# Scores and row maxima of two attentions computed one group ahead of their exponentials

## The chip, the cores and the metric

The kernel runs on one core of a Trainium2 chip. The metric is the device time of one execution in microseconds (us). Engines are named as the profile names them: PE is TensorE (matmuls; PEld is its weight loads), ACT is ScalarE, DVE is VectorE, POOL is GpSimd, SP is SyncE, which here issues DMAs.

## The reference

For each of 8 sequences of 128 tokens and 128 channels (float32 throughout):

```python
x = x + attn(cond(x, itok_2))        # cond: shared and picked experts; attn: 16 heads of 64, no mask
x = x + ffn(cond2(x, itok_8))        # cond2: adapter, layer norm; ffn: causal attention, 16 heads of 8, then MoE

scores = einsum('bqhd,bkhd->bhqk', q, k) * SCALE
attn   = softmax(scores, axis=-1)
out    = einsum('bhqk,bkhd->bqhd', attn, v) @ Wo + bo
# in ffn
x = x + attention(layernorm(x, ln1_w), c_attn_w, c_proj_w)      # causal
x = x + moe_mlp(layernorm(x, ln2_w), router_w, w1, w2)          # 8 experts, 2 of them weighted
```

## The kernel before

Each engine has its own program, written out by hand; semaphores order them. After a prologue (shared and picked experts of `cond`) all engines run a loop of 14 steps (`n_steps`), a software pipeline over the batch: at step s the first attention's projections are made for batch s+1 (`pn`), its scores and softmax for batch s (`n1`), its values and output for batch s-1 (`c1`), the adapter and second projection for s-2 (`a`), the second attention's scores and softmax for s-4 (`n2`), its values for s-5 (`c2`), the router for s-6 (`r`). The MoE matmuls (`moe_in`, `moe_out`) fill places from step 7 on, and a part of them follows the loop.

The 16 heads are taken in 4 groups of 4, one for each slot g of a step. For a group of attention t (0 or 1) the stages are: PE scores (`score1`, L628, into the two banks of `pair`; `score2`, L711 and L714, into bank 4, or from batch 4 on into banks 3 and 4 in turn), DVE row maxima (`rowmax`, L1130 and L1134), ACT exponentials (`exponentials`, L938, four heads, one activation each), DVE reciprocals of the sums (`inverse`, L1139), POOL normalisation (`normalise`, L429); and one step later PE transposes (`transpose_probs`, L646), ACT evacuation (`evac_probs`, L948), PE values (`values1` L661, `values2` L726). `score1` has one buffer: the scores of a group wait until the exponentials of the group before have read theirs (`free_scores`). `score2` has one buffer up to `both_from` (group 16, counting groups over batches), two after it.

Other work in the queues around these: on PE `project` (L610, L613), `output1` (L670), the adapter's small matmuls, `project2`; on ACT the evacuation of q and v (L954, L961), the adapter's relu (L1000) and the gelus (L967); on DVE `evac_k` (L1146), `evac_o` (L1153, which `values1` of group 2 and `output1` wait for), the adapter and layer norm arithmetic (L1273, `variance`, `standardise` L1161, L1251, L1252, L1279, which `y_transpose` L692 waits for) and `combine` (L1091, L1093). The transposes of both attentions share one bank until group 24 of the first, so each waits for the other's `evac_probs`.

The operands of `score2` are made on POOL (`split`) at the end of the adapter's step, written to DRAM by SP and read back rearranged in `pack` (L367 to L377) at the start of the next step.

## Time and profile before

| | us |
|---|---|
| median of 3 runs | 353.82 (352.95 to 355.62) |
| the profiled execution, its own time | 352.2 |
| its span, first to last instruction | 350.3 |
| PE busy in the span | 321.9 |
| ACT busy | 192.6 |
| DVE busy | 192.2 |
| POOL busy | 124.6 |

The granted clock of PE was 0.999 of full speed over the span. The profiled execution's own time is 1.9 us above its span and 1.6 us below the median. Steps in the trace are counted here from the first transposes of each: step 0 begins at 71.2 us, step 1 at 92.2, step 2 at 113.3, step 3 at 133.5, step 4 at 151.4, step 5 at 172.2, step 6 at 195.7, step 7 at 220.2, step 8 at 244.5, step 9 at 266.1, step 10 at 285.0, step 11 at 299.6 and step 12 at 315.5.

### The profile page before, as it was taken

The numbers are of one execution on the slowest core, as the hardware profiler recorded it, in microseconds if no ns is written. First come the engines' busy times: TensorE is split into PE (matmuls) and PEld (weight loads), VectorE is DVE, ScalarE is ACT, GpSimd is POOL, SyncE is SP. The second block draws the span as 40 slices with busy tenths as digits, with TensorE's granted clock in tenths as the row PEclk, the third lists the DMA queues.
The fourth block names the chain that finished last, engine by engine and source line by source line (L and its number), as shares of the span: only waits on it lengthen the run. The fifth ranks groups of instructions, "written<-read, shape, count | busy, mean of one in ns | idle before, by whom it ended". The sixth has DMA issues, their size and how long they took to land.

```text
span 350.3 us, 7516 instructions
## 1 busy us (share of the span) xinstructions
PE 321.9 (92%) x2508; PEld 246.5 (70%) x2524; DVE 192.2 (55%) x590; ACT 192.6 (55%) x689; POOL 124.6 (36%) x174
## 2 busy tenths in 40 slices
PE   8999999999999789998999999879998799989896
PEld 6457856665797667776776777558687686768786
DVE  1811234523234685758458476586774886654563
ACT  2222123253653646558597586795857769874132
POOL 2100200011222144436645546567444574243130
PEclk9999999999999999999999999999999999999999
DMA  4996560520006011413051140220502223000000
GB/s 128 310 344 212 171 195 1 153 68 0 2 0 241 0 27 49 86 56 78 19 115 26 49 73 23 78 54 30 96 0 75 42 60 72 0 18 0 2 18 15
DMA packets 47658, 26.14 MB, mean 75 GB/s; under 512 B 22788, under 2 KB 44164, under 8 KB 47492
## 3 DMA queue, kind: packets, MB, share of 16 engines
q1 hardware_dynamic: 47188, 25.58, 26.6%
q8 instruction: 21, 0.34, 0.4%
q14 instruction: 17, 0.14, 0.1%
q10 hardware_dynamic: 432, 0.08, 0.1%
HBM read 21.97 MB, written 3.67 MB: 73 GB/s over the span
## 4 chain that ended last, share of the span: by engine, by line
PE 65%; DVE 14%; ACT 9%; issue 6%; DMA 2%; POOL 2%; SPq 1%; DVEq 0%; ACTq 0%
PE bank L610 6%; PE bank L546 6%; PE bank L791 5%; PE bank L646 5%; PE bank L670 5%; PE pair L628 4%; PE bank L560 4%; PE bank L522 4%; PE bank L613 4%; PE pair L771 3%; PE bank L526 3%; PE bank L771 3%; PE bank L661 2%; ACT prob L938 2%; ACT sw L938 2%
## 5 line engine op out<-in xcount | busy, mean ns | idle before, releaser
L429 POOL TENSOR_TENSOR prob<-prob,rinv 128x512 f32<-128x512 f32 x32 | 33.3, 1042 | 90.7 <-DVE rinv L1139 90.6
L938 ACT ACTIVATE prob<-pair,negmax 128x128 f32<-128x128 f32 x128 | 45.1, 365 | 20.0 <-DVE negmax L1130 20.0
L948 ACT ACTIVATE probT<-bank 128x512 f32<-128x512 f32 x60 | 35.9, 598 | 5.3 <-PE bank L646 5.1
L791 PE MATMUL bank<-hid_all,xTw 128*128 128x128 f32 x256 | 34.9, 281 | 0.0
L1130 DVE TENSOR_REDUCE negmax<-pair 128x4 f32<-128x512 f32 x32 | 22.1, 689 | 23.0 <-PE pair L628 22.9
L791 PEld LDWEIGHTS bank<-hid_all,xTw 128*128 128x128 f32 x256 | 31.7, 191 | 3.3 <-issue 2.7
L1216 DVE SCALAR_TENSOR_TENSOR sT<-bank,wtok,sT 128x128 f32<-128x128 f32 x64 | 19.5, 344 | 12.8 <-PE bank L791 12.3
L628 PE MATMUL pair<-k,q 64*128 64x128 f32 x256 | 22.9, 297 | 3.4 <-ACT prob L938 3.3
L938 ACT ACTIVATION_READ_ACCUMULATOR prob<-pair,negmax 128x1 f32 x128 | 26.0, 203 | 0.0
L967 ACT ACTIVATE xTw<-pair 128x512 f32<-128x512 f32 x18 | 10.8, 598 | 26.9 <-PE pair L771 24.0
L429 POOL TENSOR_TENSOR sw<-sw,rinv 128x512 f32<-128x512 f32 x16 | 16.7, 1043 | 22.3 <-DVE rinv L1139 22.1
L628 PEld LDWEIGHTS pair<-k,q 64*128 64x128 f32 x256 | 16.8, 186 | 11.0 <-ACT prob L938 5.8
L1042 DVE TENSOR_SCALAR hid_all<-bank 128x512 f32<-128x512 f32 x15 | 10.4, 691 | 25.0 <-PE bank L526 12.7
L429 POOL TENSOR_TENSOR ew<-ew,rinv 128x512 f32<-128x512 f32 x16 | 16.7, 1044 | 20.4 <-DVE rinv L1139 20.4
L961 ACT ACTIVATE v<-bank 128x512 f32<-128x512 f32 x16 | 9.6, 602 | 25.7 <-PE bank L613 25.7
L1134 DVE TENSOR_REDUCE negmax<-bank 128x4 f32<-128x512 f32 x24 | 16.5, 689 | 13.0 <-PE bank L714 13.0
L546 PE MATMUL bank<-hid_all,sw 128*128 128x512 f32 x48 | 21.6, 592 | 0.0
L434 POOL TENSOR_TENSOR rstd<-veps,minus_half 128x1 f32<-128x1 f32 x24 | 13.2, 552 | 22.4 <-DVE veps L1158 22.4
L771 PE MATMUL pair<-sT,hid_all 128*128 128x256 f32 x72 | 18.9, 390 | 0.3 <-ACT xTw L967 0.3
L646 PE MATMUL bank<-ident,prob 128*128 128x128 f32 x112 | 17.7, 281 | 1.5 <-issue 1.5
L613 PE MATMUL bank<-wv_s,cT 128*128 128x512 f32 x32 | 17.1, 615 | 1.8 <-ACT v L961 1.6
L610 PE MATMUL bank<-cT,wk_s 128*128 128x128 f32 x128 | 18.3, 286 | 0.0
(183 smaller groups left out, 732.8 us busy)
## 6 DMA issues: line engine op xcount, KB each, us to landing
ew<-in_L_cond_expert_wi SPq DMA_DIRECT2D x8, 512.0 KB, 3.8
ew<-in_L_cond_expert_wo SPq DMA_DIRECT2D x8, 512.0 KB, 5.1
k_dram<-pieces SPq DMA_DIRECT2D x24, 96.0 KB, 1.8
ew<-q_dram SPq DMA_DIRECT2D x24, 96.0 KB
ew<-k_dram SPq DMA_DIRECT2D x24, 96.0 KB
hid_all<-in_L_ffn_w SPq DMA_DIRECT2D x1, 1024.0 KB, 4.8
sw<-in_L_cond_share_wi SPq DMA_DIRECT2D x3, 256.0 KB, 4.6
sw<-in_L_cond_share_wo SPq DMA_DIRECT2D x3, 256.0 KB, 5.4
```

The lines of the kernel that those rows point to most:

```text
L429: g.tensor_tensor(part, part, rinv[t][b % 2][:, heads].unsqueeze(2).broadcast_to([P, HG, P]), ALU.mult).then_inc(norm_done[t], 1)
L546: last = mm(shared_bank(si)[:, :], swo[:, i, c, :], hid[n % 8][:, :], start=(c == 0), stop=(c == FC - 1))
L610: last = mm(b_proj[:, c * P:(c + 1) * P], w[:, ch * P:(ch + 1) * P], cT[:, b, :], start=True, stop=True)
L613: last = mm(b_proj[:, :], cT[:, b, :], wv_s[:, half * 512:(half + 1) * 512], start=True, stop=True)
L628: last = mm(pair[:, odd, c * P:(c + 1) * P], q1[b % 2][rows, ch, :], k1[b % 2][rows, ch, :], start=True, stop=True)
L646: last = nc.tensor.transpose(probT_bank(t, m)[:, h * P:(h + 1) * P], prob[t][b % 2][:, g * HG + h, :], ident[:, :])
L771: last = mm(hidden_moe(n)[:, c * GM * P:(c + 1) * GM * P], mw1[:, (e * MC + c) * P:(e * MC + c + 1) * P], zT[:, g * GM:(g + 1) * GM, :], s ...
L791: last = mm(moe_bank(k)[:, bb * P:(bb + 1) * P], hM[k % 4][:, (c * GM + bb) * P:(c * GM + bb + 1) * P], mw2[:, e * MC + c, :], start=(c == ...
L938: last = a_(prob[t][b % 2][:, head, :], shown, ACT.Exp, bias=negmax[t][b % 2][:, head:head + 1], accum_out=rowsum[t][b % 2][:, head:head + 1])
L948: a_(probT[t][m % held][:, :, :], probT_bank(t, m)[:, :], ACT.Copy).then_inc(pT_done[t], 1)
L1130: v.tensor_reduce(largest.rearrange("p (c o) -> p o c", o=2), half_score.rearrange("p o (c k) -> p o c k", c=2), AX.X, ALU.max, negate=Tru ...
L1216: last = v.scalar_tensor_tensor(acc[:, b, :], moe_bank(k)[:, bb * P:(bb + 1) * P], wtok[:, b, e:e + 1], acc[:, b, :], op0=ALU.mult, op1=AL ...
```

## The change

In slot g the kernel now computes the scores and row maxima of group g+1, and in slot 3 those of group 0 of the next batch; the exponentials of group g come first in slot g on ACT. Group 0 is scored, and its exponentials are made, at the end of the step before: `ahead(step, t, g)` gives the batch and group (t is 0 or 1; the second attention is four steps behind). The very first group of the first attention is scored ahead of the loop. On PE the scores move from behind the transposes of the same attention to behind `project`, `values1` and `values2`. On DVE `rowmax` moves behind `evac_k` but stays ahead of the adapter's arithmetic of the slot, `evac_o` and `combine` (the second one moves behind the adapter's arithmetic); each `inverse` is now in its own slot. The second buffer of `score2` is used from group 18 on.

```diff
-        both_from = GB * NG
+        both_from = GB * NG + 2
+        def ahead(step, t, g):
+            b, g = divmod(NG * (step - 4 * t) + g + 1, NG)
+            return (b, g) if 0 <= b < B else None
# PE
+            score1(0, 0)
             ...
                     if c1 is not None:
                         transpose_probs(0, c1, g)
-                    if n1 is not None:
-                        score1(n1, g)
                     if a is not None and g == 0:
                         adapter_transpose(a)
                     if pn is not None:
                         project(pn, g)
                     if c1 is not None and g == 2:
                         values1(c1, 0)
                         values1(c1, 1)
+                    if ahead(step, 0, g):
+                        score1(*ahead(step, 0, g))
             ...
                     if c2 is not None:
                         transpose_probs(1, c2, g)
-                    if n2 is not None:
-                        score2(n2, g)
             ...
                     if c2 is not None and g:
                         values2(c2, g - 1)
+                    if ahead(step, 1, g):
+                        score2(*ahead(step, 1, g))
# ACT
+            exponentials(0, 0, 0)
             ...
+                    if n1 is not None and g:
+                        exponentials(0, n1, g)
                     if c1 is not None:
                         evac_probs(0, c1, g)
-                    if n1 is not None:
-                        exponentials(0, n1, g)
+                    if n2 is not None and g:
+                        exponentials(1, n2, g)
                     if c2 is not None:
                         evac_probs(1, c2, g)
             ...
-                    if n2 is not None:
-                        exponentials(1, n2, g)
             ...
                 if pn is not None:
                     evac_v(pn, 0)
+                    exponentials(0, pn, 0)
+                if ahead(step, 1, NG - 1):
+                    exponentials(1, *ahead(step, 1, NG - 1))
+                if pn is not None:
                     evac_v(pn, 1)
# DVE
+            rowmax(0, 0, 0)
             for b in range(2, GB):
                 combine(b)
             ...
-                    if n1 is not None:
-                        rowmax(0, n1, g)
-                        if g:
-                            inverse(0, n1, g - 1)
             ...
+                    if ahead(step, 0, g):
+                        rowmax(0, *ahead(step, 0, g))
+                    if n1 is not None:
+                        inverse(0, n1, g)
             ...
-                    if n2 is not None:
-                        rowmax(1, n2, g)
-                        if g:
-                            inverse(1, n2, g - 1)
-                    if slot in combine_in_slot:
-                        combine(combine_in_slot[slot])
-                    if c1 is not None and g == 2:
-                        evac_o(c1, 0)
             ...
+                    if ahead(step, 1, g):
+                        rowmax(1, *ahead(step, 1, g))
+                    if n2 is not None:
+                        inverse(1, n2, g)
+                    if slot in combine_in_slot:
+                        combine(combine_in_slot[slot])
+                    if c1 is not None and g == 2:
+                        evac_o(c1, 0)
             ...
-                if n1 is not None:
-                    inverse(0, n1, NG - 1)
                 if c1 is not None:
                     evac_o(c1, 1)
-                if n2 is not None:
-                    inverse(1, n2, NG - 1)
```

## Rows read from the trace of the kernel before

**Rows 1.** The page, busy time, share of the span and instructions of engines.

```profile
PE 321.9 (92%) x2508; PEld 246.5 (70%) x2524; DVE 192.2 (55%) x590; ACT 192.6 (55%) x689; POOL 124.6 (36%) x174
```

**Rows 2.** Waits of PE: who waited for whom: us in total, times, longest us.

```profile
PE pair L628 <- ACT prob L938: 3.3, 6, 2.0
...
PE bank L711 <- ACT sw L938: 2.1, 2, 1.3
PE bank L726 <- ACT probT L948: 2.1, 3, 1.2
...
PE bank L711 <- ACT ew L938: 1.0, 2, 0.8
```

**Rows 3.** The waits of all engines, two of ACT's.

```profile
ACT v L961 <- PE bank L613: 25.7, 15, 3.5
...
ACT prob L938 <- DVE negmax L1130: 20.0, 20, 2.0
```

**Rows 4.** Groups by line: busy us, mean ns | idle us before, its releaser.

```profile
L938 ACT ACTIVATE prob<-pair,negmax 128x128 f32<-128x128 f32 x128 | 45.1, 365 | 20.0 <-DVE negmax L1130 20.0
L948 ACT ACTIVATE probT<-bank 128x512 f32<-128x512 f32 x60 | 35.9, 598 | 5.3 <-PE bank L646 5.1
...
L1130 DVE TENSOR_REDUCE negmax<-pair 128x4 f32<-128x512 f32 x32 | 22.1, 689 | 23.0 <-PE pair L628 22.9
```

**Rows 5.** Timeline of PE in step 0: start us, us, what [idle before <-releaser].

```profile
78.93 1.98 PE L522 MATMUL bank<-xT,sw 128*128 128x512 f32 x4 [0.50 <-ACT hid_all L891]
```

**Rows 6.** Timeline of DVE in step 0.

```profile
71.97 0.69 DVE L1130 TENSOR_REDUCE negmax<-pair 128x4 f32<-128x512 f32 x1 [3.42 <-PE pair L628]
```

**Rows 7.** Timeline of PE in step 3, slot 3 and after.

```profile
143.51 0.71 PE L628 MATMUL pair<-k,q 64*128 64x128 f32 x8
144.15 1.16 PE L610 MATMUL bank<-cT,wk_s 128*128 128x128 f32 x8
145.24 1.09 PE L661 MATMUL bank<-probT,v 128*64 128x128 f32 x16
...
148.04 2.02 PE L670 MATMUL bank<-wo_s,oT 128*128 128x128 f32 x16 [0.48 <-DVE oT L1153]
```

**Rows 8.** Timeline of DVE in step 3: the adapter's arithmetic begins; `evac_o`.

```profile
142.61 0.34 DVE L1161 TENSOR_SCALAR eT<-eT,mv,rstd 128x128 f32<-128x128 f32 x1
...
144.26 0.69 DVE L1153 COPY oT<-bank 128x512 f32<-128x512 f32 x1
```

**Rows 9.** Timeline of PE in step 4: scores of group 3, then `output1`.

```profile
165.30 0.39 PE L711 MATMUL bank<-causal,ident_bf 128*128 128x512 bf16 x1 [0.82 <-ACT ew L938]
...
168.81 2.02 PE L670 MATMUL bank<-wo_s,oT 128*128 128x128 f32 x16 [0.43 <-DVE oT L1153]
```

**Rows 10.** Timeline of PE in step 6: transposes of slot 3, then `output1`.

```profile
211.81 0.63 PE L646 MATMUL bank<-ident,sw 128*128 128x128 f32 x4 [0.47 <-issue]
...
215.78 2.02 PE L670 MATMUL bank<-wo_s,oT 128*128 128x128 f32 x16
```

**Rows 11.** Timeline of PE in step 7: scores of group 3, then `output1`.

```profile
234.04 0.39 PE L711 MATMUL bank<-causal,ident_bf 128*128 128x512 bf16 x1 [1.32 <-ACT sw L938]
...
237.56 2.02 PE L670 MATMUL bank<-wo_s,oT 128*128 128x128 f32 x16 [0.37 <-DVE oT L1153]
```

**Rows 12.** Timeline of PE in steps 8 and 11.

```profile
250.51 0.63 PE L646 MATMUL pair<-ident,prob 128*128 128x128 f32 x4 [0.53 <-ACT probT L948]
...
310.51 0.30 PE L744 MATMUL bank<-ident,eT 128*128 128x128 f32 x1 [0.53 <-DVE oT L1295]
```

**Rows 13.** The chain that ended last, within step 9: start us, us, what.

```profile
267.91 1.28 ACT L938
...
270.84 0.28 DVE eT L1273
...
278.54 0.33 PE bank L692
```

**Rows 14.** One us of step 9: busy of each engine, clock, DMA share, GB/s.

```profile
273.00:274.00 1.00, 1.00 (x11) 1.00 (x10) 0.90 (x4) 0.08 (x1) 0.00 (x0) 1.00 0.32 54
```

## The prediction

> **What bounds the kernel now.** I read the page first. PE is busy for 92% of the span and no other compute engine for more than 55% [rows 1], so what counts is what keeps PE from its next matmul. The Trainium skill, "Perfetto Trace Analysis", at its opening, calls matmul busy time a bad metric of closeness to the limit, because matmuls are pipelined. The trace agrees in part: the weight loads stand at 70% beside the 92% [rows 1]. Then I read the waits of PE. Those for exponentials, which the change is aimed at, are 3.3 + 2.1 + 1.0 = 6.4 us in ten waits, and 2.1 us more are values waiting for transposed probabilities that ACT brings late [rows 2]. ACT waits 20.0 us for row maxima, since scores, maxima and exponentials of a group follow one another inside one slot; but it also waits 25.7 us for the v projections at the ends of steps, time in which it has nothing else to do [rows 3]. So the prize on PE is some 6 to 9 us of 350, not the 20 us on ACT, which is not the bound.
>
> **Costs per piece.** Four exponentials are 45.1 / 32 = 1.4 us on ACT, an evacuation of transposed probabilities 0.6, a row maximum 0.69 [rows 4]. On PE the scores take 0.64 us, from 143.51 to 144.15, and a quarter of the q or k projection after them 1.09, of which I put 0.2 down to the change from half-height to full-height operands; values of two groups take 1.0 [rows 7]. No instruction is added or removed: only order changes, so everything below is waits, but for the 0.2: each group of scores still enters and leaves half-height operands once, so I take 0. Its bounds are 32 x 0.2 = 6.4 us lost if the projection ahead of the scores costs as much as the one behind them did, and as much gained if the new neighbours hide it; neither row shows a reason, and the range holds about half of either. What I work out is when `output1` and the next step's first transposes can start, slot by slot, with these pieces.
>
> **Group 0 to the end of the step before.** 1.4 us (with both attentions 2.8) leave slot 0 on ACT and go where ACT waits up to 3.5 us for the second v projection [rows 3]; so the second `evac_v` is not delayed where `output1` lies between the two projections. In step 0 it does not: both follow at once, `evac_v` comes 0.5 us later, and PE waits for it in step 1. The number of activation table changes stays the same: the exponentials of group 0 come before the gelus, those of group 1 reload the table, and group 0 in slot 0 does not any more.
>
> **Step 0.** The maximum of the first group was ready at 72.6 [rows 6], its exponentials at about 74.1. The second scores now stand before the expert matmuls of the slot, which covered that time; PE reaches them at about 72.9 and waits 1.2 us. A later wait of 0.5 to 0.7 us [rows 5] goes, since the exponentials no longer hold up ACT's relus there, and one of 0.3 appears in slot 2. With the 0.5 of the v evacuation: 1.3 us lost. Steps 1 and 2: step 1 is dense with expert matmuls; in step 2 the longest PE wait, 2.0 us [rows 2], behind `combine` on DVE, goes, but DVE itself then sets when `evac_o` is ready. I take 0 for both, between -2.0 and +1.
>
> **Steps 3 and 4, where I expect a loss.** In slot 2 the scores of group 3 now come behind `values1`. From their end the maximum and the exponentials take 0.7 + 1.4 + 0.1 = 2.2 us before `score1` of the next batch may start in slot 3, and between them PE has only transposes and a projection, 1.5 us: a wait of 0.6. On DVE that late maximum stands ahead of the adapter's arithmetic, 1.65 us from 142.61 to 144.26, and `evac_o` behind it [rows 8]; `values1` of group 2, then `evac_k`, the layer norm, the second `evac_o` and `output1` follow in turn. Counting these through, `output1` starts 15.4 us after the step begins at 133.5 instead of 14.5 [rows 7]: 0.9 lost, though 0.8 of small waits on exponentials went. In step 4 `score2` of the next batch in slot 3 waits for exponentials of group 3 (one buffer), about 1.9 us, in place of the 0.82 in the same slot now; its row maximum stands ahead of the second `evac_o`. `output1` comes at 18.3 instead of 17.4 [rows 9]: 0.9 lost.
>
> The Trainium skill, "TensorE: Matmul & The Clock Gate", section on the architectural detail of the array, says that ACT and DVE are strict FIFO. By it a maximum that waits for its scores holds up `evac_o` and the adapter on DVE however ready they are; if that held at every slot the sum would be that of the third rival below.
>
> **Steps 5 and 6.** Here transposes, values and scores of the second attention fill PE between `score1` and what it waits for. The waits at the shared transpose bank, such as 0.47 at 211.81, go, since `evac_probs` no longer comes after exponentials that wait for their maximum; one wait of 0.4 in slot 1 comes (ACT's evacuation, q and four exponentials, 2.5 to 2.9 us, against 2.5 on PE). `output1` starts 19.6 instead of 20.1 us into the step [rows 10]: 0.45 gained in each, 0.9 together.
>
> **Steps 7 to 11.** Step 7 is bound by ACT: per slot 2 x 1.4 + 2 x 0.5 = 3.8 us against 3.0 on PE. With slot 0 relieved, ACT ends 2 us sooner, but `score2` of the next batch now waits for its last exponentials; `output1` at 236.6 instead of 237.56 [rows 11]: 1.0 gained. Step 8: `evac_probs` of the first attention no longer stands behind table load and exponentials, and the 0.5 at 250.51 goes, with 0.1 of start-up [rows 12]. Step 9: the chain runs from the table load at 267.91 over the exponentials of group 0 to the adapter at 270.84, and on to `y_transpose` at 278.54 [rows 13]; the adapter waits there for an `inverse`, which comes a step end sooner. It starts at about 268.9, but the transposes of slot 2 still wait for one table load, one group of exponentials and one evacuation as now; I get `y_transpose` at 276.8: 1.7 gained. Step 10: 0.2. Step 11: the values wait as now, since exponentials of group 3 stand ahead of the evacuation, but the wait before 310.51 goes [rows 12]: 0.7. Together 4.2 us. Everything after step 11 is matmuls that follow at once, so what is gained before reaches the end.
>
> **SP.** The operands of `score2` are wanted one slot sooner. In step 9 the reads still run between 273 and 274, at a DMA share of 0.32 [rows 14], and the first scores of batch 6 come at about 274.4. So 0 here, up to 0.5 us in each of steps 3, 9 and 10 if they land later than I read.
>
> **The sum.** -1.3 - 0.9 - 0.9 + 0.9 + 4.2 = 2.0 us gained. The profiled execution would go from 352.2 to 350.2, the span from 350.3 to 348.3. Its own time was 1.6 below the median of the runs, 353.82; so I forecast 351.8 for the median. About 1% (3.5 us) is what a measurement of this kernel tells from no change.
>
> **The rivals.** (1) *Clean gain.* The 6.4 us of waits for exponentials go and DVE has slack enough that nothing comes in their place: 353.8 - 6.4 = 347.4. For it: DVE is busy 55% only [rows 1]. Against it: in steps 2 to 4 it is a queue, not a share, that delays `evac_o`. (2) *Nothing moves.* Losses of the early steps equal the gains of the late ones, 353.8; for it, that most of the path is PE's own work. (3) *The queue bites.* A row maximum that waits for scores placed late on PE holds back `evac_o` and the adapter in every one of steps 2 to 7, each 0.9 us: 5.4, with 1.3 of step 0, against 3.2 gained in steps 8 to 11: +3.5, 357.3. It decides from the point where `evac_o` ends later than the v projection of slot 4 and `y_transpose`, about 2.0 us after `values1` of group 2 and 3 begin; in step 3 it is past that, in step 6 I find it 0.2 us short of it. (4) The kernel may not do what it says only if the scores ahead wait so long that they fall back into the old order; that is (2) in effect, and it has no chance of its own.
>
> **Chances.** Forecast 0.42, (1) 0.25, (2) 0.15, (3) 0.18. The forecast's own range is 349.5 to 354.5; (1) reaches down to 345 if the late probabilities of [rows 2] go too, (3) up to 360. I set 347.0 to 356.5, leaving out some 0.1 on each side. Faster by over 1% is below 350.3: 0.06 of the forecast and 0.24 of (1), 0.30; slower by over 1%, above 357.4, a part of (3) and of unmeasured DMA delay, 0.13; the rest, 0.57, within 1%.
>
> **What would show it.** In the profile after: ACT's 20.0 us for row maxima falls below 5; PE's waits of L628 for ACT in step 0 and steps 3 and 4 are 0.5 us and more, and `output1` (L670) waits for DVE by more than the 0.48 it does now in step 3; step 7 is 1 us shorter, step 9 1.7 us shorter. It would be wrong if step 3 and 4 are shorter than before (then rival 1), if L670's wait grows in steps 5 and 6 (rival 3), or if L714 waits for the DMA.

## The result and the profile after

The changed kernel takes 358.39 us in the median of 13 executions (355.68 to 359.73), the kernel before 353.14 (352.26 to 355.68): a ratio of 1.0121, 95% interval 1.0099 to 1.0143. It is slower by 1.2%; I had forecast 351.8 and a range that ended at 356.5.

The executions also differ in PE's granted clock. Five of the 13 had a mean clock of 0.999 or more and took 355.7 to 356.2; the kernel before takes 352.1 to 352.4 at that clock. So 3.6 of the 5.3 us between the medians are lost in every execution, and 1.7 go with a clock that falls more often. "At full clock" below means executions like these.

The page of the changed kernel, engines:

```profile
PE 321.9 (91%) x2524; PEld 246.7 (69%) x2524; DVE 196.9 (55%) x590; ACT 193.1 (54%) x689; POOL 124.2 (35%) x174
```

PE's work is the same 321.9 us as in [rows 1]; DVE has as many instructions as before and is busy 4.7 us longer. The waits of PE in the changed kernel (us in total, times, longest):

```profile
PE pair L634 <- ACT prob L945: 7.6, 11, 1.2
PE bank L717 <- ACT ew L945: 2.9, 3, 1.6
PE bank L717 <- ACT sw L945: 2.8, 2, 2.6
...
PE bank L676 <- DVE oT L1165: 1.6, 3, 1.0
...
PE bank L616 <- ACT v L968: 1.0, 4, 0.3
...
PE pair L717 <- DMA ew<-k_dram: 0.8, 1, 0.8
```

The waits for exponentials, 6.4 us in [rows 2], are now 7.6 + 2.9 + 2.8 = 13.3. ACT's side moved as the change says:

```profile
ACT prob L945 <- DVE negmax L1142: 11.1, 10, 2.4
```

from 20.0 [rows 3] to 11.1; I had said below 5. DVE's wait for the first attention's scores grew from 22.9 [rows 4] to 32.6, while its wait for the second's fell from 13.0 to 5.7. So ACT did wait less, and PE, which bounds the kernel, waits for ACT's exponentials twice as long.

Where the span grew: the marks below say how much later (us) than in the kernel before `output1` starts in steps 1 to 8, `y_transpose` in step 9 and `z_transpose` in steps 10 and 11. The second line is each step's own part, the third what I had forecast for it:

```
step          1      2      3      4      5      6      7      8     y9    z10    z11   end
after      +2.86  +2.71  +4.49  +5.32  +4.82  +4.32  +5.09  +5.42  +4.06  +4.41  +4.53  +4.90
own part   +2.86  -0.15  +1.78  +0.83  -0.50  -0.50  +0.77  +0.33  -1.36  +0.35  +0.12  +0.37
forecast   +1.3    0     +0.9   +0.9   -0.45  -0.45  -1.0   -0.6   -1.7   -0.2   -0.7    0
```

The marks compare places, not work done. From step 1 on the changed kernel has scored one group of the first attention more when it reaches a mark, 0.64 us of PE [rows 7], and step 7 gives that back; for the second attention it is about 0.5 us (from 148.70 to 149.25), from step 3 to the end of its scores. These are estimates from single rows.

*Step 0.* The foreseen wait is there, 1.07 us at 74.17, and so are a wait of 0.24 in slot 2 and one of 0.35 for `evac_v`; the 0.5 of [rows 5] is gone. Together that is 1.16 for my 1.3. Another wait I had not seen, in slot 3; first PE, then ACT (start us, us, what [idle before <-releaser]):

```profile
89.78 0.49 PE L634 MATMUL pair<-k,q 64*128 64x128 f32 x4 [1.19 <-ACT prob L945]
```

```profile
87.73 0.60 ACT L903 ACTIVATE sT<-bank 128x512 f32<-128x512 f32 x1 [4.43 <-PE bank L552]
88.23 0.36 ACT L945 ACTIVATE prob<-pair,negmax 128x128 f32<-128x128 f32 x1
```

`shared_evac` of slot 2 waits 4.43 us for a job of PE and stands ahead of the exponentials of slot 3, although their maximum is long made.

*Step 3*, PE at the turn of slot 3 and at its end, then DVE:

```profile
147.90 0.71 PE L634 MATMUL pair<-k,q 64*128 64x128 f32 x8 [0.85 <-ACT prob L945]
...
152.53 0.68 PE L676 MATMUL bank<-wo_s,oT 128*128 128x128 f32 x4 [0.96 <-DVE oT L1165]
```

```profile
150.17 1.01 DVE L1284 TENSOR_TENSOR eT<-eT,ln_bc 128x128 f32<-128x128 f32 x1
151.10 0.68 DVE L1146 TENSOR_REDUCE negmax<-bank 128x4 f32<-128x512 f32 x1
151.70 0.68 DVE L1165 COPY oT<-bank 128x512 f32<-128x512 f32 x1
```

The maximum of the second attention's group ahead (151.10) stands before `evac_o`, which `output1` waits for, 0.96 us instead of 0.48 [rows 7]. The operation of 1.01 us ahead of both lies beside one of GpSimd (149.98 to 151.03), which matters below. *Step 4* has a wait of 1.6 us for exponentials where I forecast 1.9.

*Step 7* was to gain 1.0 and loses 0.8. PE:

```profile
235.80 0.42 PE L732 MATMUL bank<-probT,v 128*32 128x128 f32 x8
238.83 0.60 PE L717 MATMUL bank<-causal,ident_bf 128*128 128x512 bf16 x1 [2.60 <-ACT sw L945]
...
239.78 1.98 PE L667 MATMUL bank<-probT,v 128*64 128x128 f32 x16
```

This is the first group of the next batch. In the kernel before the score in this place was that of the batch's last group, and it waited 1.32 us [rows 11]. Behind the wait the 16 multiplications take 1.98 us, where step 3 has 1.09 [rows 7]. The windows (stretch, length, busy us and instructions of each engine, granted clock, DMA share, GB/s):

```profile
238.00:239.00 1.00, 0.17 (x1) 0.12 (x2) 0.97 (x2) 1.00 (x6) 1.00 (x2) 0.94 0.10 20
239.00:240.00 1.00, 1.00 (x7) 0.58 (x7) 0.53 (x2) 0.26 (x1) 1.00 (x2) 0.50 0.14 40
240.00:241.00 1.00, 1.00 (x12) 1.00 (x12) 0.66 (x2) 0.39 (x3) 0.57 (x2) 0.50 0.13 40
241.00:242.00 1.00, 1.00 (x16) 0.56 (x12) 0.20 (x1) 1.00 (x7) 0.78 (x1) 0.50 0.33 97
```

The clock is at 0.50, the level of 1.2 GHz, for 3 us after PE had stood still for 2.6. Why the exponentials were late shows on DVE, with GpSimd beside it:

```profile
232.14 1.12 DVE L1173 TENSOR_SCALAR eT<-eT,mv,rstd 128x128 f32<-128x128 f32 x1
233.30 1.03 DVE L1296 TENSOR_TENSOR eT<-eT,ln_bc 128x128 f32<-128x128 f32 x1
234.25 0.68 DVE L1142 TENSOR_REDUCE negmax<-pair 128x4 f32<-128x512 f32 x1
```

```profile
232.14 1.04 POOL L435 TENSOR_TENSOR prob<-prob,rinv 128x512 f32<-128x512 f32 x1
233.14 1.04 POOL L435 TENSOR_TENSOR sw<-sw,rinv 128x512 f32<-128x512 f32 x1
```

The two operations that normalise z take 2.15 us. The scores that the maximum at 234.25 reads were complete at 233.5. In the kernel before the pair was short:

```profile
228.12 0.37 DVE L1161 TENSOR_SCALAR eT<-eT,mv,rstd 128x128 f32<-128x128 f32 x1
228.53 0.29 DVE L1283 TENSOR_TENSOR eT<-eT,ln_bc 128x128 f32<-128x128 f32 x1
```

```profile
227.37 1.04 POOL L429 TENSOR_TENSOR sw<-sw,rinv 128x512 f32<-128x512 f32 x1 [0.92 <-DVE rinv L1139]
228.37 0.56 POOL L434 TENSOR_TENSOR rstd<-veps,minus_half 128x1 f32<-128x1 f32 x1
```

The first began 0.29 us before a normalisation of GpSimd ended, the second stood beside an operation on a single column. Long operations of this kind are not new: eight of DVE's 128x128 TENSOR_TENSOR take 1.01 us in the kernel before and twelve take 1.01 to 1.03 in the changed one. What is new is which ones: the z pair is now long in step 6 (209.80 and 210.95) and step 7, and this is part of DVE's 4.7 us.

*Later.* In step 9 the gain came (1.36), less than forecast because the first score of the group ahead now waits for its operands:

```profile
280.51 0.38 PE L717 MATMUL pair<-causal,ident_bf 128*128 128x512 bf16 x1 [0.78 <-DMA ew<-k_dram]
```

Between the marks of steps 10 and 11 nothing was gained. The wait before 310.51 went, but the multiplication behind the first GELU waits 0.82 us (0.26 before), and the values, which I took to wait as before, 1.16 us where they had waited 0.40 at 308.46. Behind the mark the router waits 0.79 (0.38 before).

```profile
313.68 0.42 PE L732 MATMUL bank<-probT,v 128*32 128x128 f32 x8 [1.16 <-ACT probT L955]
```

### The profile page after: what moved, and what is told of

The parts are those of the page before. It is cut to its first block, busy times and chain, and to the rows that moved or that the text cites. A ratio compares the mean times of both kernels' runs of the same rounds, so it can differ in the third digit from the quotient of the medians.

```text
span 355.2 us, 7531 instructions
## 1 busy us (share of the span) xinstructions
PE 321.9 (91%) x2524; PEld 246.7 (69%) x2524; DVE 196.9 (55%) x590; ACT 193.1 (54%) x689; POOL 124.2 (35%) x174
## 4 chain that ended last, share of the span: by engine, by line
PE 65%; DVE 14%; ACT 12%; issue 7%; POOL 0%; DVEq 0%; ACTq 0%; POOLq 0%
PE bank L552 6%; PE bank L797 6%; PE bank L616 5%; PE pair L634 4%; PE bank L676 4%; PE bank L528 4%; PE bank L566 4%; ACT prob L945 4%; PE bank L652 4%; PE pair L777 4%; PE bank L777 3%; PE bank L619 3%; PE bank L532 3%; PE bank L667 3%; ACT sw L945 2%
## 5 line engine op out<-in xcount | busy, mean ns | idle before, releaser
L945 ACT ACTIVATE prob<-pair,negmax 128x128 f32<-128x128 f32 x128 | 44.9, 364 | 11.2 <-DVE negmax L1142 11.1
L1142 DVE TENSOR_REDUCE negmax<-pair 128x4 f32<-128x512 f32 x32 | 22.0, 688 | 32.6 <-PE pair L634 32.6
L634 PE MATMUL pair<-k,q 64*128 64x128 f32 x256 | 22.9, 297 | 7.7 <-ACT prob L945 7.6
L968 ACT ACTIVATE v<-bank 128x512 f32<-128x512 f32 x16 | 9.6, 597 | 25.0 <-PE bank L619 24.9
L945 ACT ACTIVATE ew<-bank,negmax 128x128 f32<-128x128 f32 x52 | 18.4, 375 | 2.5 <-DVE negmax L1146 2.5
L616 PE MATMUL bank<-cT,wq_s 128*128 128x128 f32 x128 | 17.5, 280 | 1.2 <-ACT v L968 1.0
```

The costliest lines, as they stand in the source:

```text
L616: last = mm(b_proj[:, c * P:(c + 1) * P], w[:, ch * P:(ch + 1) * P], cT[:, b, :], start=True, stop=True)
L634: last = mm(pair[:, odd, c * P:(c + 1) * P], q1[b % 2][rows, ch, :], k1[b % 2][rows, ch, :], start=True, stop=True)
L945: last = a_(prob[t][b % 2][:, head, :], shown, ACT.Exp, bias=negmax[t][b % 2][:, head:head + 1], accum_out=rowsum[t][b % 2][:, head:head + 1])
L1142: v.tensor_reduce(largest.rearrange("p (c o) -> p o c", o=2), half_score.rearrange("p o (c k) -> p o c k", c=2), AX.X, ALU.max, negate=Tru ...
```

## The experiments

Each experiment is an edit of one of the two kernels or of an earlier experiment. At the start there were two theories. W: each loss is one wait that a moved score or exponential brings into its own slot; undo that place and it goes. Q (rival 3): VectorE's queue, `evac_o` behind late maxima in every step. Later ones: C (an order loop across engines), R (the loop through the score banks), P (GpSimd beside VectorE), J (getting ahead costs, not being ahead).

```
kernel                  median us   ratio to the kernel before, 95%     full clock
after                     358.39    1.0121  1.0099 to 1.0143            355.7 to 356.2
e1_first_only             387.27    1.0963  1.092  to 1.1005
e2_second_only            375.79    1.0639  1.0602 to 1.0676
e3_next_behind_output     356.44    1.0098  1.0063 to 1.0134            355.6 to 355.9
e4_fill_wait              356.32    1.0115  1.0067 to 1.0163            356.1 to 356.5
e5_behind_jobs            355.69    1.0062  1.0038 to 1.0085            354.5 to 354.8
e6_tail_only              353.61    1.0028  1.0001 to 1.0054            353.5
e7_slot0_evac_o           359.09    1.0186  1.0156 to 1.0216
e8_second_exp_first       356.17    1.0058  1.002  to 1.0096
e9_tail_in_slot0          353.63    1.0006  0.9982 to 1.003             353.1
e10_z_early               354.54    1.0025  0.9998 to 1.0051            353.6 to 354.0
e11_from_step5            355.66    1.0056  1.002  to 1.0093            353.8 to 353.9
e12_max_twice             363.81    1.0274  1.0238 to 1.0311
e13_z_early_before        352.56    0.9968  0.9949 to 0.9987
e14_join_at_end           351.94    0.9948  0.9921 to 0.9976            351.1 to 351.2
e15_join_step6            352.75    0.9963  0.9942 to 0.9984
e16_max_twice_before      360.78    1.0167  1.0128 to 1.0206
e17_join_z_late           354.26    1.0032  1.0007 to 1.0058            352.6
e18_changed_z_early       356.14    1.0075  1.0045 to 1.0104            354.9
```

The marks of some, us later than in the profiled execution of the kernel before. Some of these executions have stretches at a clock of 0.50, which the marks contain: from 238 in e5, from 122 in e11, e13, e14 and e15, from 124 in e12, e16 and e17.

```
step      1      2      3      4      5      6      7      8     y9    z10
e3     +3.07  +2.93  +4.11  +4.84  +4.40  +3.91  +2.71  +4.17  +2.82  +3.17
e4     +3.06  +2.91  +4.69  +5.53  +5.03  +4.54  +4.00  +4.34  +2.98  +3.33
e5     +1.96  +1.81  +3.00  +3.73  +3.28  +2.78  +1.60  +4.11  +2.75  +3.20
e6     +0.33  +0.33  +0.33  +0.34  +0.34  +0.33  +0.33  +1.81  +0.46  +0.82
e9     +0.08  +0.07  +0.07  +0.05  +0.03  +0.01  +0.01  +1.06  -0.30  +0.05
e10    +2.02  +1.88  +3.07  +3.80  +3.37  +2.56  +0.67  +1.46  +0.04  +0.91
e11    +0.33  +1.00  +1.00  +0.99  +4.38  +3.55  +1.20  +2.25  +0.82  +1.68
e12    +3.54  +6.31 +10.04 +11.34 +11.52 +11.03 +11.00 +12.03 +10.68 +11.03
e13    +0.00  +0.86  +0.86  +0.87  +0.87  +0.76  +0.56  +0.56  +0.28  +0.47
e14    +0.11  +0.93  +0.93  +0.91  +2.60  +1.77  -0.13  -0.15  -0.44  -0.26
e15    -0.02  +1.78  +1.77  +1.75  +1.73  +3.05  +1.15  +1.15  +0.85  +1.03
e16    +0.81  +4.63  +7.49  +7.50  +7.50  +7.50  +7.50  +7.50  +7.51  +8.65
e17    +0.22  +0.64  +0.64  +0.65  +2.36  +1.88  +0.69  +0.69  +0.69  +1.83
```

### One attention ahead at a time: e1, e2, e8

```diff
# e1: after, the second attention back; e2: before, the second ahead. ACT in a slot:
# e1   exponentials(0, n1, g); evac_probs x2; evac_q; hA; exponentials(1, n2, g)
# e2   evac_probs(0, c1, g); exponentials(0, n1, g); exponentials(1, n2, g); ...
# e8   exponentials(1, n2, g); evac_probs(0, c1, g); exponentials(0, n1, g); ...
```

> The first attention runs one group ahead as in the changed kernel; the second is back in the order of the kernel before. Theory W (each loss is a wait that a score or an exponential moved ahead brings into its own slot, at a few places): the losses of steps 0 and 1 (+2.9 us by the output projection of step 1) and part of step 3 (+1.8) stay, the waits of the second scores of steps 4 and 7 (1.6 and 2.6 us) and the fall of the clock in step 7 go, and so do the gains of steps 5, 6 and 9 that belong to the second attention: about 355.5 us, with no stretch at a granted clock of 0.50 behind 70 us. Rival Q (VectorE's queue: a late row maximum holds back the copy of the attention's output and the adapter in every step, whichever attention is ahead): about half of the 5 us from steps 2 to 7 evenly, 356, and the first attention's maxima alone bring the output projection's waits back.

> The kernel before with the second attention alone one group ahead. Theory W: nothing is lost before step 3 (the marks of steps 0 to 2 lie within 0.3 us of the kernel before); +1.5 to 2.5 us in step 4, -0.5 in steps 5 and 6 each, and in step 7 the score of the last single batch waits 2 to 3 us for the exponentials, with the clock at 0.50 behind it in some executions; step 9 gains 1.4: about 354 to 356 us. Rival Q: the output projection waits for VectorE in each of the steps 4 to 7, +0.5 each, and step 7 is no worse than the others: 355.

Both theories missed, by about 20 us (375.8) and over 30 (387.3). ACT of e2 in step 6, the first and the last exponential of each attention:

```profile
222.62 0.37 ACT L944 ACTIVATE prob<-pair,negmax 128x128 f32<-128x128 f32 x1 [1.29 <-DVE negmax L1139]
...
223.67 0.37 ACT L944 ACTIVATE prob<-pair,negmax 128x128 f32<-128x128 f32 x1
...
224.01 0.38 ACT L944 ACTIVATE ew<-bank,negmax 128x128 f32<-128x128 f32 x1
...
225.04 0.40 ACT L944 ACTIVATE ew<-bank,negmax 128x128 f32<-128x128 f32 x1
```

The second attention's exponentials, whose maximum is a slot old, stand behind the first's, which wait for a score of this very slot; and PE's next second score waits for them. In e2 PE's second scores wait 18.2 us for ACT, against 5.7 in the changed kernel. So each slot is one round score, maximum, eight exponentials, score.

> The kernel of e2_second_only (375.8 us), with one order changed: on ScalarE the second attention's exponentials, whose maxima are ready since the slot before, stand ahead of the first attention's, which wait for this slot's score. Theory C (the loss of 23 us is a loop: the second score waits for its group's exponentials, these stand behind the first attention's, and these wait for the score of the same slot): the slots of steps 4 to 7 come back from 7 us to 5.6, and the time falls by 18 us or more, to 353 to 358 us. Rival (VectorE's late second maximum makes the loss): it stays above 370.

One line moved gives 19.6 us back, as theory C said. The half step e2 therefore prices its own queue order. For e1 there was no such test: there the first attention's scores wait 24.9 us for ACT, and a round of the same kind is likely but not shown. In both the mean clock fell too, to 0.942 to 0.972. Neither says anything on the shares of the two attentions; that split stays open.

### The score of the next batch, and the clock: e3, e4

```diff
# e3, steps up to 7: no longer in slot 3 (maximum behind x2, exponentials behind evac_v(pn, 1))
                 if c1 is not None:
                     output1(c1)
+                if step < B and ahead(step, 1, NG - 1):
+                    score2(*ahead(step, 1, NG - 1))
# e4, ahead of that score in step 7, slot 3
+                        for _ in range(10):
+                            mm(b_adapt[:, 0:P], ident[:, :], ident[:, :], start=True, stop=True)
```

> The changed kernel, but in the steps up to 7 the second attention's first group of the next batch is scored behind the output projection, its maximum behind the addition to x2 and its exponential behind the last copy of the values. Theory W: the waits of 1.6 us in step 4 and 2.6 us in step 7 fall to under 0.5 each and the clock stays at 1.00 in step 7: 353.5 to 355 us, which leaves the losses of steps 0 and 3. Rival Q: the row maximum that stood ahead of the copy of the output is gone from one slot of five; nothing else changes, 357 to 358.

356.44, above what W gave. The score's wait is gone, but at the same place the values of the first attention now wait 1.72 us for `evac_o`, whose place is behind the late maximum: at full clock e3 gains 0.1 us by the medians. What it gains is the clock, which was at 1.00 in step 7 and 0.995 or above in all six executions.

> The changed kernel with ten matrix multiplications of the identity (128x128, into a free bank, results unused) ahead of the score that waits 2.6 us in slot 3 of step 7; they lie in the wait. If the low granted clock behind that wait is the wait's doing, the clock of 240 to 242 us stays at 1.00 and the time falls by about 1.5 us against the changed kernel, to 356 to 357 (and its executions no longer fall into two heaps near 356 and 358.5). If the clock falls by itself (rival), the time stays at 358.4 or rises by up to 0.6 us, the ten multiplications' own time.

356.32, as expected if the wait makes the clock fall. PE is busy in the old wait from 236.36 to 238.86, and the score waits 0.18 us. Its windows at the same place:

```profile
239.00:240.00 1.00, 0.96 (x13) 0.74 (x15) 0.93 (x2) 0.47 (x1) 1.00 (x2) 1.00 0.14 34
240.00:241.00 1.00, 1.00 (x23) 0.63 (x17) 0.74 (x3) 0.58 (x3) 0.98 (x2) 1.00 0.15 42
```

By the marks step 7 now gains 0.54 us where the changed kernel lost 0.77, so 1.3 us of that step are the clock's. Five of six executions were at full clock, against 5 of 13 of the changed kernel. Ten useless multiplications (20 instructions in the profile) in the wait are worth 2 us of the median and cost 0.4 at full clock. One execution still had 0.986, so it is a matter of how often.

### Steps 0 and 1: e5

```diff
-                    if ahead(step, 0, g):
-                        score1(*ahead(step, 0, g))
                     if slot in up_in_slot:
                         up(up_in_slot[slot])
                     if slot in down_in_slot:
                         down(down_in_slot[slot])
+                    if ahead(step, 0, g):
+                        score1(*ahead(step, 0, g))
# on VectorE the maximum behind relus and job_out likewise
```

> The third experiment's kernel (next batch scored behind the output projection, 356.4 us) and in the slots of steps 0 and 1 that carry a job of the shared expert the first attention's score stands behind the job's matrix multiplications, its maximum behind the job's copies. Theory W: the score's waits of 1.07, 0.24 and 1.19 us at 74, 83 and 90 us fall away, as the job covers them: 2.0 to 2.6 us less, 353.8 to 354.4. Rival: the maxima and exponentials then come later and the waits return at the next transposes, 356.

The three waits went, the score at 89.69 waits for nothing. But a wait of 0.50 for ACT's relu is back at 79.09, the one that I had read in [rows 5], and the mark of step 1 came down by 1.1, not the 2.0 to 2.6 that W gave; at 355.69 the time is the rival's. What is left at that mark, 2.0 us, lies where no job stands: 0.85 for exponentials at 109.05, 0.35 for `evac_v`, and the 0.64 of the group scored early.

### What bounds steps 1 to 3: e12, e16

```diff
+                if t == 0 and 1 <= b <= 3:
+                    link(v.tensor_reduce(...))   # the same maximum, once more
                 if t == 0:
                     v.tensor_reduce(...)
```

> The changed kernel with the first attention's row maximum made twice over for the batches 1 to 3 (12 groups, 0.7 us each, the result is the same). Theory R (in the steps 1 to 3 a loop through the one pair of score banks sets the pace: score, maximum, exponentials, next score; in whichever slot the score stands, the loop stays as long): nearly each of the 12 lengthens the path by 0.6 to 0.7 us, 5 to 8 us in all, 363 to 366 us, and the mark of step 3's output projection goes from 152.5 to 158 or later. Rival (TensorE's own order binds, and the maximum has slack since the score stands a slot earlier): under 2 us.

> The kernel before with the first attention's row maximum made twice for the batches 1 to 3, as e12_max_twice had it on the changed kernel, where the marks moved by 5.6 us (step 3) and 6.0 us (step 4). If the loop through the score banks binds in the kernel before as well, the mark of step 3's output projection moves by 4.5 to 7 us, 358 to 360 us. If the order before left slack there, by under 3 us.

12 maxima of 0.69 us are 8.3. On the changed kernel the mark of step 3 moved by 10.04 - 4.49 = 5.6, on the kernel before by 7.5, at 360.78 somewhat above my range. Part of both is the clock, which fell to 0.50 in e16 from 124 to 130, and in e12 from 124 to 127 and from 155 to 157. A short stretch of this kind cost 0.86 us in e13 and one from 122 to 128 cost 1.8 in e15, so I estimate that some 3.8 of the 5.6 and 5.7 of the 7.5 are the maxima's.

This fits theory R: `pair` is one buffer, a score (0.71), a maximum (0.69) and four exponentials (1.4) follow one another through it, and a score moved ahead of its slot moves the wait to its front without making the round shorter. PE's waits for the first attention's exponentials grew from 7.6 to 10.5 us in e12 and from 3.3 to 5.2 in e16. It is not the whole of it. In the changed kernel less than half of the 8.3 us shows in the path, and a maximum made twice also lengthens VectorE's queue: in e12 `y_transpose` of step 2 waits 1.13 us for DVE instead of 0.41. A longer exponential, or a second buffer, would have told the two apart and was not run.

### Other places: e7, e6, e9

> The kernel of e5_behind_jobs, with two orders changed: from step 1 on the score in slot 0 stands ahead of the projection, which waits 0.2 to 0.4 us for the last copy of the values, and VectorE copies the first half of the attention's output ahead of the adapter's work instead of behind the second attention's maximum. Theory W: the projection's waits go in steps 1 to 6 (0.3 us each) and in step 7 the wait of 1.99 us for that copy falls under 0.5: 3 us less than e5_behind_jobs, 351. Rival (ScalarE is late by then whatever VectorE does): the waits only change their place, within 0.7 us of e5_behind_jobs.

359.09, outside both ranges and 3.4 us worse than e5. The mark of step 1 improved by 0.4 as meant; but `evac_o` ahead of the adapter put the adapter behind it, and in step 4:

```profile
171.32 0.33 PE L698 MATMUL bank<-ident,eT 128*128 128x128 f32 x1 [1.33 <-DVE eT L1292]
```

One wait was exchanged for another in the same queue. In the profiled execution the clock is at 0.50 behind it, `output1` takes 3.41 us instead of 2.02, and the mark of step 5 is 1.9 us worse against e5 than that of step 4. That execution is only 1.4 us slower than the profiled one of e5, and none of e7 was at full clock, so part of the 3.4 is the clock. The two edits were made together, and the split was not run.

> The kernel before, with the second attention one group ahead from step 8 on alone, where the first attention is over; the score of batch 4's first group stands behind the output projection of step 7. Theory W: nothing changes up to step 7 (marks within 0.3 us of the kernel before), and of the waits for transposed probabilities in step 9 (1.4 us gained in the changed kernel) most goes: 351.3 to 352.3 us against 352.7 to 353.1 of the kernel before. Rival: the gain of step 9 in the changed kernel was only a loss of step 8 taken back, and the time is that of the kernel before or 0.5 us more.

> The kernel before; from step 8 on the second attention runs one group ahead, and it gets ahead inside slot 0 of step 8 (batch 4's first group is scored there as before, its second group behind it), so that no exponential stands ahead of the GELUs at the end of step 7. Theory X (in e6_tail_only the tail lost 1.5 us in step 8 because the exponentials at the end of step 7 delay the GELUs, and gained 1.4 in step 9): the loss of step 8 falls to under 0.5 and the gain stays: 352.2 to 352.7 us against 353.2 of the kernel before. Rival Y (the gain of step 9 is only the loss of step 8 taken back, a fixed amount of the ScalarE's work has to be done by the end of step 9): step 9 gains nothing, and the time is that of the kernel before or up to 0.8 us more.

The rivals were right on the time both times. e6 loses 1.48 in step 8 and gains 1.35 in step 9. The loss begins on ACT, where the exponentials of batch 4 put the table load at 242.64 instead of 237.77, and PE waits 0.58 us for the first GELU:

```profile
242.64 1.28 ACT L977 ACT_TABLE_LOAD   x1
```

```profile
244.58 1.99 PE L777 MATMUL pair<-sT,hid_all 128*128 128x256 f32 x8 [0.58 <-ACT xTw L977]
```

Avoid that (e9), and the score made ahead in slot 1 waits instead (1.07 us for exponentials at 249.93): +1.05 in step 8, -0.30 net after step 9, +0.05 by step 10. So there is a gain in step 9, 1.35 us of the 1.7 that I forecast, and not none as the rival of e9 had it; but step 8 pays for most or all of it.

### VectorE and GpSimd, and a faster kernel: e10, e11, e13, e14, e15, e17, e18

```diff
# e10 on e5, e13 on before, e18 on after: first in slot 1 instead of last
+                    if r is not None and g == 1:
+                        dve.wait_ge(rstdz_done, r + 1)
+                        standardise(2, zn[:, :], u2[:, :])
+                        v.tensor_tensor(z_s[:, :], zn[:, :], ln2_bc[:, :], ALU.mult).then_inc(z_done, 1)
```

> The kernel of e5_behind_jobs (355.7 us); VectorE normalises z in slot 1 of steps 6 and later ahead of the row maxima instead of at the slot's end. Theory P (the wait of step 7 comes from VectorE: its two operations on z take 1.12 and 1.03 us instead of 0.37 and 0.29 while GpSimd normalises two groups beside them, and hold the row maximum of slot 2 back): the long pair no longer lies ahead of that maximum, and the wait of 1.99 us ahead of the values in slot 3 of step 7 falls under 0.7: 354.0 to 354.8 us. Rival (ScalarE's sixteen exponentials of the slots 2 and 3 are the limit): the wait stays above 1.5 us and the time within 0.4 of e5_behind_jobs.

> The changed kernel (358.4 us) with z normalised first in slot 1. If the operations on z hold the row maximum of slot 2 in step 7, the score's wait of 2.6 us in slot 3 falls to 1.0 to 1.9 us, the clock stays at 1.00 behind it more often, and the time falls by 1 to 2.5 us, to 356 to 357.4. If they don't, the wait stays above 2.3 us and the time within 0.6 of 358.

> The kernel before with one change: VectorE normalises z first in slot 1 instead of last. If the gains of step 7 seen in e10 and e11 are those of this order, the mark of step 7's output projection comes 0.7 us earlier or more and the time falls to 352.0 to 352.8. If they belong to running ahead, nothing changes by more than 0.4 us, up or down, as the wait of 1.3 us in slot 3 of step 7 is for exponentials whose maximum isn't behind z there.

e10: 354.54, and at full clock 0.9 us below e5. The wait ahead of the values, e5 and then e10:

```profile
236.85 1.09 PE L667 MATMUL bank<-probT,v 128*64 128x128 f32 x16 [1.72 <-DVE oT L1169]
```

```profile
235.95 1.09 PE L667 MATMUL bank<-probT,v 128*64 128x128 f32 x16 [1.03 <-DVE oT L1169]
```

That is 0.7 us less, and 1.03 remain where I expected under 0.7. They lie in VectorE's queue, not in ScalarE's: from 232.24 to 235.89 VectorE does a maximum, the adapter's arithmetic, the second maximum and then this copy without a gap. e18: 356.14, 2.25 less than the changed kernel; in its profiled execution the score waited 1.91 us instead of 2.60, at my upper bound, and the clock fell behind it all the same. e13: the marks from step 4 to step 7 came 0.3 nearer, not 0.7, while the median fell by 0.3%, which full-clock executions don't confirm (none of e13's was at full clock; the lowest is 352.24 against 352.11): on the kernel before this order is worth little. So the place of the z pair costs something when the groups run ahead, and little otherwise. The edits move the pair; that it would not be in the way at its short length is argued from the rows (233.5 against 234.25) and was not run.

> The kernel before up to step 4; both attentions get one group ahead in slot 0 of step 5, the second one falls back at the end of step 7 and gets ahead again in slot 0 of step 8; z is normalised first in slot 1. Theory W with X and P: the losses of steps 0, 3 and 4 are not there, the gains of steps 5 to 7 are (0.5, 0.5 and 1.0 us), getting ahead costs 0.3 to 0.8 once: 350.8 to 352.2 us, faster than the kernel before. Rival Q: VectorE's longer queue takes it back in steps 5 to 7 as in the changed kernel's step 7: 353 to 355.

355.66, outside both ranges: getting ahead inside slot 0 costs 4.38 - 0.99 = 3.4 us instead of 0.3 to 0.8. PE waits 1.18 us at 176.77 and 1.99 at 180.85 for the exponentials of the group just scored. Steps 6 and 7 then gave 3.2 back. So the next kernel gets ahead at a step's end, where `output1`, the projection and the adapter's transposes cover the round:

```diff
+        def late(step, t):
+            if step == ahead_from - 1 or (t and ahead_from <= step < B - 1):
+                return next_group(step, t, NG - 1)
...
                 if c1 is not None:
                     output1(c1)
+                if late(step, 0):
+                    score1(*late(step, 0))
+                if late(step, 1):
+                    score2(*late(step, 1))
# up to step 4 and from step 8 on: the order of the kernel before. e15: from step 5 on
```

> The kernel before up to step 4 and from step 8 on; both attentions get ahead behind the output projection at the end of step 4 and run one group ahead through steps 5 to 7 (z first in slot 1). In e11_from_step5 getting ahead inside slot 0 of step 5 cost 3.4 us, and steps 6 and 7 gave 3.2 back. Theory J (the cost is that of getting ahead where nothing covers it): step 5 costs under 0.8 us, steps 6 and 7 gain 2.5 to 3.2: 350.5 to 351.8 us, faster than the kernel before. Rival (being ahead in step 5 is what costs, since steps 6 and 7 only took the waits back): the mark of step 7 stays at that of the kernel before, 353 to 354.

> As e14_join_at_end, but getting ahead at the end of step 5. Theory J: the same, less the gain that step 5 may give and what step 6 then pays for the start: 350.5 to 352.2 us. Rival: 353 to 354.

> e14_join_at_end (351.9 us) with z normalised last in slot 1 again, as in both given kernels. If the two operations on z, 1.12 and 1.03 us long beside GpSimd's normalising, are what holds step 7, the gain of steps 6 and 7 (2.7 us) shrinks by 1 to 1.7 us: 352.9 to 353.6. If running ahead alone makes the gain, under 0.5 us changes: 351.7 to 352.4.

e14 takes 351.94, just above its range, ratio 0.9948 (0.9921 to 0.9976): faster than both kernels, at full clock by 1.0 to 1.2 us than the kernel before, a difference of half a per cent. It holds e13's edit too, which had 0.9968 by itself. Getting ahead costs 1.7 in step 5, more than the 0.8 I gave it: eight exponentials stand ahead of the transposed probabilities on ACT, and PE waits

```profile
178.58 0.63 PE L665 MATMUL bank<-ident,ew 128*128 128x128 f32 x4 [1.26 <-ACT probT L975]
```

Steps 6 and 7 gain 0.83 and 1.90; part of the cost and of the gain is the two groups scored early, about 1.1 us that come back in step 7. e15 pays 1.3 in step 6 and gains 1.9 in step 7, and at 352.75 misses its range. e17, with z late again, is 2.3 us above e14 by the median, above its range, and 1.4 at full clock; its values wait 1.74 us for `evac_o` in step 7 instead of 1.03, and the step gains 1.19 instead of 1.90. With z late the whole gain over the kernel before is gone, so neither edit gives it alone.

## Why the prediction was wrong

Forecast 2.0 us gained, measured 4.9 lost in the profiled execution. The sum was of waits alone; it left out that a group scored early is also work ahead of the marks (0.64 us from step 1 to step 6). By its steps:

- *Group 0 to the end of the step before*: the cover I named, ACT's wait for the second v projection, holds for ACT, but PE's first projection of steps 1 and 3 to 5 now waits 0.2 to 0.35 us for `evac_v`, since no score stands ahead of it any more. Mis-sized: 1.0 us in four waits, of which 0.5 were in the forecast, for step 1.
- *Step 0*, 1.3: 2.86 at the mark of step 1. The terms I had came to 1.16. What failed is that I followed PE past the jobs and not ACT past `shared_evac`, 1.19 us; the rest is about the 0.64. e5 shows that placing the scores behind the jobs takes 1.1 back.
- *Steps 1 and 2*, 0: right in sum for step 2, where the 2.0 us of [rows 2] went and came back as 0.87 and 0.91 at two other scores and 0.52 at a projection; e12 and e16 speak for the round through one buffer as the reason.
- *Step 3*, 0.9: mis-sized, 1.8. The mechanism is the one described; the missing part is the second attention's maximum (0.68) ahead of `evac_o`, and an operation before it that takes 1.01 us beside GpSimd.
- *Step 4*, 0.9: measured 0.83. *Steps 5 and 6*, 0.45 gained each: measured 0.50 each.
- *Step 7*, 1.0 gained: measured 0.77 lost, the largest miss of one step, 1.8 us. The step of the working that failed is the wait of the next batch's score for its exponentials, which I let ACT alone set. I took DVE's durations from rows of the old order; in the new order z's two operations lie beside GpSimd and take 1.5 us more, and behind them, through the single buffer, the score waits 2.60. Then the clock fell, which no term of the sum held: with the wait filled (e4) the step gains 0.54, so 1.3 of the 1.8 us are the clock's and 0.5 are left for the rest.
- *Steps 8, 10, 11*, 1.5 gained: measured 0.8 lost, in sum a larger miss than step 7's, and at full clock the largest. I counted the waits that go and not those that come: in step 8 the 0.5 went, and 0.65 (0.22 before) for `x2T` and 0.48 for `sT` came, in step 10 one of 0.45 for transposed probabilities, and then the 0.82 and 1.16 above. The 0.82 fits exponentials standing ahead of the GELUs, whose table load comes 4.94 us later in step 10 at a mark of 4.41; that order was tested for the end of step 7 only (e6).
- *Step 9*, 1.7: measured 1.36, mostly borrowed from step 8 (e6, e9).
- *SP*: 0, with up to 0.5 per step allowed: one wait of 0.78, in step 9.
- Of the rivals, (3) named the right sign and nearly the time, 357.3, but not the cause: `evac_o` held `output1` back by over 0.5 us in step 3 alone. (1) fell with the profile after, where 13.3 us of waits for exponentials stand in place of 6.4 and of none.

At full clock the experiments take the loss apart so far: 3.6 us in the changed kernel, 0.1 less with e3, 1.1 less with e5 and 0.9 less with e10; the 1.5 that remain are a balance, since e10's marks still lose 2.0 by step 1, 1.9 in steps 3 and 4 and 0.8 in step 8, and gain in steps 5 to 7 and 9. What stays open: that rest, the shares of the two attentions, how much of steps 1 to 3 is the round through `pair` and how much VectorE's queue, and why a wait of the same length is followed by the low clock in some executions only.

## What to carry to other kernels

Running a producer one group ahead can gain little where producer and consumer share one buffer. Make one link of the round twice before you reorder: if the time grows by nearly all of it, the links in that queue bind, and another order alone won't help. A second buffer is then the thing to try; it was not tried here. Get ahead where other work covers the round, at a step's end, and only through the steps where the profile shows the gain. Work out for each queue what comes as well as what goes. And when an order changes, take the durations of VectorE's operations again, since some of them depend on what GpSimd does beside them.

## What the hardware showed that I had not expected

*VectorE beside GpSimd.* The 128x128 TENSOR_SCALAR and TENSOR_TENSOR whose operands lie in SBUF take 0.32 and 0.29 us in most places, and 1.12 and 1.01 to 1.03 where they begin together with a GpSimd operation of 1.04 or up to 0.2 us after it. They end 0.08 and 0.15 us after it (233.26 and 233.18; 234.33 and 234.18). A copy out of a score bank at 237.23, with GpSimd busy from 237.23 to 238.27, kept its 0.66, and the layer norm's BATCH_NORM_STATS2, which reads one 128x128 operand in SBUF, kept its 0.29 at 274.32 with GpSimd busy from 273.99 to 275.03. The Trainium skill, "SBUF — State Buffer", section "SBUF: two separate sides", says that a VectorE instruction with two SBUF inputs (against a GpSimd one that reads SBUF) or in one of its two-port modes and a GpSimd instruction lock common ports against each other, for the whole instruction of the one that starts first, while the other stands still. The trace agrees, with those ends and with the two that kept their length.

*The clock after a wait.* The longest wait of steps 1 to 3, 2.0 us in [rows 2], ends at 121.71 in the kernel before and the clock stays at 1.00; in e13, which does not differ from it before step 6, the clock is at 0.50 (1.2 GHz) behind it (stretch, length, PE busy, clock, DMA share, GB/s):

```profile
120.00:122.00 2.00, 0.29 (x2) 0.87 0.00 0
122.00:124.00 2.00, 2.00 (x13) 0.50 0.00 0
124.00:126.00 2.00, 2.00 (x22) 0.78 0.04 8
```

and its mark of step 2 is 0.86 us later for that alone. In e15, equally unchanged there, the stretch was twice as long and the mark 1.8 us later. So a single profiled execution carries errors of 0.9 to 1.8 us per such stretch, and what an order change is worth has to be read where both traces show 1.00.
